# A state-space tower on eight cores: the sixth group of batch 0 multiplied by ScalarE, and two tiles in three of the weighted inputs of its fifth and seventh group made there

### What does this kernel compute?

```python
half = 0.5 * dE * A
denom = 1.0 - half
A_bar = (1.0 + half) / denom
B_bar = jnp.sqrt(dE) * B_sel[:, :, None, :] / denom
x_in = 0.5 * (x + x_prev)
Bx = B_bar * x_in[..., None]
_, all_h = lax.associative_scan(op, (A_bar, Bx), axis=1)
y = jnp.sum(C_sel[:, :, None, :] * all_h, axis=-1)
return y + D_param * x
```

### Which lines change?

BY_ACT gets group 5, so ScalarE multiplies it (after tile 18 in its list), GpSimd adds its products and VectorE doesn't accumulate it. For groups 4 and 6, GpSimd makes the third tile of w alone; ScalarE makes the other two in eight multiplications of 128x128, after its entries of tile 8 and tile 14.

```diff
-    BY_ACT = (1, 3, 8, 10, 12)
-    PRODUCTS_AT = (6, 12, 27, 33, 39)
+    BY_ACT = (1, 3, 5, 8, 10, 12)
+    PRODUCTS_AT = (6, 12, 18, 27, 33, 39)
+    W_BY_ACT, W_AT = (4, 6), (8, 14)
...
+        w_by_act = sem("w_by_act")
...
-            for half in range(2):
+            for half in range(0 if group in W_BY_ACT else 2):
                 js = slice(half * JB // 2, (half + 1) * JB // 2)
...
+            def build_w_lo(group):
+
+                b, g = divmod(group, GROUPS)
+                act.wait_ge(v_ready, TG * (group - WR + 1))
+                for j in range(JB):
+                    for nn in range(2):
+                        n = 2 * g + nn
+                        last = nc.scalar.mul(w[:, group % WR, j, nn, :], s[b][:, j, 0:P], bc[b][:, j, n:n + 1])
+                last.then_inc(w_by_act, 1)
...
                     gelu(UP_AT.index(k))
+                if tile in W_AT:
+                    build_w_lo(W_BY_ACT[W_AT.index(tile)])
                 if tile in PRODUCTS_AT:
...
-                elif r == 0:
+                elif r == 0 and group in W_BY_ACT:
+                    pe.wait_ge(w_by_act, W_BY_ACT.index(group) + 1)
+                elif r == (2 if group in W_BY_ACT else 0):
                     pe.wait_ge(w_ready, group)
```

### Where does the old version spend its time?

How to read it: one execution, slowest core, us unless ns; L and a number is a source line. 1 busy time by engine, 2 the same in 40 slices (tenths; PEclk the granted TensorE clock), 3 DMA queues, 4 the chain that set the end, 5 groups by cost and what they waited for, 6 DMA issues and landing times. The chain is left out here.

```text
span 178.6 us, 2933 instructions; the slowest of 8 cores (174.2 to 178.6 us)
## 1 busy us (share of the span) xinstructions
PE 148.1 (83%) x1021; PEld 117.3 (66%) x1021; DVE 149.1 (84%) x338; ACT 106.0 (59%) x210; POOL 106.0 (59%) x107
## 2 busy tenths in 40 slices
PE   6745999799899946899988877798998967698991
PEld 4523886468378936878877675776786866584371
DVE  6503497797999999999999999969879999995693
ACT  2010013455999699998943344897989962045850
POOL 4774024303005999949999997599999972142000
PEclk9965589999999999999999999999999999999658
DMA  2578940000000000000000000000000000100102
GB/s 38 114 166 37 172 108 0 0 0 0 4 0 0 2 0 6 2 0 0 0 4 0 0 0 4 0 0 2 4 0 2 0 4 0 44 0 4 44 0 88
DMA packets 5538, 3.78 MB, mean 21 GB/s; under 512 B 2402, under 2 KB 4948, under 8 KB 5524
## 3 DMA queue, kind: packets, MB, share of 16 engines
q1 hardware_dynamic: 4980, 3.56, 9.7%
q0 software_dynamic: 256, 0.03, 0.7%
q10 hardware_dynamic: 288, 0.01, 0.1%
HBM read 2.81 MB, written 0.79 MB: 20 GB/s over the span
## 5 line engine op out<-in xcount | busy, mean ns | idle before, releaser
L1337 PE MATMUL banks<-bidiag,w 128*128 128x129 f32 (+1 forms) x384 | 50.0, 280 | 8.2 <-DVE e L1087 7.6
L1087 DVE TENSOR_TENSOR_SCAN e<-banks,abar 128x512 f32<-128x512 f32 x48 | 56.0, 1207 | 0.3 <-PE banks L1337 0.2
L1337 PEld LDWEIGHTS banks<-bidiag,w 128*128 128x128 f32 x384 | 45.6, 191 | 11.3 <-DVE e L1087 7.2
L352 POOL TENSOR_TENSOR w<-s,bc 128x512 f32<-128x512 f32 x30 | 31.6, 1073 | 13.6 <-DVE s L1011 13.5
L732 ACT ACTIVATE abar<-xT_lo,abias_lo 128x512 f32<-128x512 f32 x32 | 22.6, 731 | 13.7 <-DVE e L1087 13.6
L1360 PE MATMUL banks<-ident,e 128*128 128x128 f32 x192 | 25.9, 277 | 5.5 <-DVE acc L1107 2.4
L1107 DVE SCALAR_TENSOR_TENSOR acc<-banks,bc,acc 128x192 f32<-128x192 f32 x80 | 27.6, 409 | 2.5 <-PE banks L1360 2.5
L1360 PEld LDWEIGHTS banks<-ident,e 128*128 128x128 f32 x192 | 20.7, 140 | 9.7 <-DVE acc L1107 4.6
L1203 PE MATMUL banks<-up 128*128 128x256 bf16 x120 | 19.5, 316 | 1.4 <-DVE wx_hi L841 1.4
L537 POOL TENSOR_TENSOR skip<-skip,prod 128x768 f32<-128x768 f32 x10 | 18.2, 1822 | 3.0 <-ACT prod L742 2.7
L1203 PEld LDWEIGHTS banks<-up 128*128 128x128 bf16 x120 | 13.0, 113 | 6.9 <-issue 2.6
(11 more groups left out here) (217 smaller groups left out, 248.8 us busy)
## 6 DMA issues: line engine op xcount, KB each, us to landing
out_h<-xn SPq DMA_DIRECT2D x4, 192.0 KB, 2.0
w2raw<-in_ffn_w2T SPq DMA_DIRECT2D x1, 576.0 KB, 6.3
vid_b<-in_var_ids SPq DMA_DIRECT2D x2, 256.0 KB, 4.6
wraw_lo<-in_ffn_w1T SPq DMA_DIRECT2D x1, 384.0 KB, 8.9
aa_row<-in_alpha_a SPq DMA_DIRECT2D x1, 384.0 KB, 6.9
wraw_hi<-in_ffn_w1T SPq DMA_DIRECT2D x1, 192.0 KB, 10.1
feat<-in_tok_table,tok_sb POOLq DMA_INDIRECT x8
aw_row<-in_alpha_w SPq DMA_DIRECT2D x1, 96.0 KB, 4.8
```

The costliest lines, as they stand in the source:

```text
L352: first = eng.tensor_tensor(w[:, slot, js, 0:2, :], s[b][:, js, 0:P].unsqueeze(2).broadcast_to([P, JB // 2, 2, P]), of_states[:, js].broad ...
L1087: nc.vector.tensor_tensor_scan(e[:, tile % ER, :], v_ps[:, tile % VR, :], abar[:, tile % AR, :], 0.0, ALU.add, ALU.mult).then_inc(scan_don ...
L1337: last = nc.tensor.matmul(v_ps[:, tile % VR, j * P:j * P + cols], w[:, group % WR, j, r, :], bidiag[:, 0:cols], start=(j == 0), stop=(j == ...
```

### How fast was the old version?

| | |
|---|---|
| time, median of 3 | 179.92 us |
| the profiled execution | 180.39 us |
| its span, slowest core | 178.6 us (cores 174.2 to 178.6) |
| busy: PE, DVE | 148.1 us (83%), 149.1 us (84%) |
| busy: ACT, POOL | 106.0 us (59%), 106.0 us (59%) |
| scans, DVE L1087 | x48, 1207 ns each, from 59.9 to 152.6 us |
| product additions, POOL L537 | x10, 1822 ns each |

### Faster or slower?

The edit cost 2.2% of the run time.

| | before | after |
|---|---|---|
| median (10 runs each) | 180.09 us | 183.83 us |
| ratio after / before | | 1.0218, 95% interval 1.0151 to 1.0285 |
| VectorE busy (slowest core) | 149.1 us | 147.1 us |
| ScalarE busy | 106.0 us | 112.5 us |
| product additions on GpSimd (L537 before, L539 after) | x10 | x12 |

The kernel became slower by 2.2%, about 3.9 us by the ratio. The ratio leaves out executions over 1.5% above the fastest of their kernel: three of the ten after the change (186.32 to 189.38 us; the other seven have a median of 183.2 us), and the profiled one, at 185.95 us, is of that kind too. To compare cores and runs, times are counted from a core's own first scan (59.95 us into the span on core 4 before, 58.42 on core 6 after).

What follows compares the result with a forecast made beforehand. The prediction took VectorE, never idle from 90 to 112 us with GpSimd nearly as full, as the bound; its wait for the merge outweighs the 2.7 us saved: 179.9 + 2.4 = 182.3 us, range 180.7 to 183.7.

Steps and rivals of the forecast that it cites:

- VectorE is saved two halves of 1.37 us: On VectorE, group 5's accumulation goes away, which taken alone would end the kernel up to 2.7 us sooner.
- GpSimd comes to the additions of group 5 no earlier than it came to the merge before: On GpSimd, w of group 8 ends at 97.6 to 98.6 us and group 5's products near 98.5; merge began at 98.58 before.
- The rival forecast: GpSimd starts group 5's additions at 94 to 95 us, merge in time, 178.0 us; faster by over 0.3% given 0.11.
- 3.73 and 1.04 us stand between that point and VectorE: Before group 6, additions and the merge's first half give VectorE skip at 102.4 to 103.4, not 100.64: 1.8 to 2.8 lost.
- I see nothing that gives it back: Behind VectorE's wait, work is as before and the rings already full, so the 2.4 us loss stays to the end.
- The new multiplications delay ScalarE's list, and cost at most 3.0 us a group: On ScalarE, eight 128x128 multiplications cost at most 8 x 0.38 = 3.0 us; group 3's products come some 2 us later.

### Why was the prediction right in its direction and too small?

The main cause of the slowdown is that VectorE waits for GpSimd's merge (the addition of acc to skip, which VectorE reads in group 6), and the merge now stands behind two additions of group 5's products, 3.73 us. Times here are counted from a core's first scan. VectorE began its accumulation of group 6 without a wait 40.7 us after the first scan before, and after a wait of 3.73 us at 43.5 in the changed kernel, on the cores whose clock stayed up. Putting the merge ahead of those additions, with every engine's work unchanged and group 5's share left out of batch 0's result, took most of the loss away (181.62 us, ratio to before 1.0047 in place of 1.0218). Giving ScalarE the products alone, with all of w on GpSimd, kept the wait and a loss: group 6 began at 43.5 us on every core, and the kernel took 183.22 us (1.022, interval 1.0071 to 1.0368).

- **VectorE is saved two halves of 1.37 us.** Right in the work, which is gone. None of it reached the end, as the wait for the merge, 3.73 us in the changed kernel, swallowed it; with the products alone moved, VectorE stood idle for 5.31 us.
- **GpSimd comes to the additions of group 5 no earlier than it came to the merge before.** Right. It came there 38.6 us after the first scan, before and after. The rival forecast, by which it would start them 4 us earlier and the merge would be in time for 178.0 us, did not happen: ScalarE's products of group 5 ended 38.5 us after the first scan (96.95 - 58.42 on core 6), as forecast. GpSimd was done with w 0.7 us sooner than before, and waited 0.63 us for them.
- **3.73 and 1.04 us stand between that point and VectorE, for a loss of 1.8 to 2.8 us, taken as 2.4.** These are the additions and the first half of the merge. The mechanism is right, and the term too small: on the cores whose clock stayed up the loss is 43.49 - 40.69 = 2.80 us. The prediction's own terms don't allow its lower end: products ready near 98.5, then 3.73 and 1.04, put VectorE at 103.3 at the earliest and not at 102.4, a loss of at least 2.6 us.
- **"I see nothing that gives it back", and nothing added to it.** Here the sum failed: it put at nothing what the change does to TensorE. The change puts two new waits into TensorE's row, for w from ScalarE (1.77 and 2.12 us), and a third of 3.80 us while VectorE stands still. On four of eight cores the clock was lower after the wait of 2.12 us, and twelve transposes took 2.48 us in place of 1.47; group 5's products, which wait for transposes, came later, and with them additions, merge and VectorE, by 1.3 to 1.8 us beyond the 2.80. After the third wait the clock was 0.50 between 105 and 110 us on core 6, and there five cores lost about 0.6 us more: the last scan of core 6 came 95.97 us after the first, 3.37 later than before, where the merge explains 2.80. With matmuls put into the three waits, all cores agreed within 0.10 us at group 6, and the last scan of the median core came 2.9 us later than before; in the changed kernel it came 3.8 us later (96.37 and 92.61 us). So in the scans of the profiled execution the merge is 2.9 us, and the clock 0.9 on the median core and up to 2.3 on the worst. The forecast was 182.3 us, and at 183.83 us the time lay just above the range, which ended at 183.7.
- **The new multiplications delay ScalarE's list, and cost at most 3.0 us a group.** Right as a bound, 2.46 us measured. The Trainium skill, "ScalarE: Activation LUTs", section "Rules for kernel authors", budgets about 0.3 us for an ACTIVATE with its bias from a pointer operand and 0.83 ns for an element; the estimate from it is 8 x (0.3 us + 128 x 0.83 ns) = 3.25 us, and the trace has less, 2.46 for the eight. But only their effect on GpSimd was weighed, and not that TensorE needs this w at the head of the group: with these multiplications alone, and group 5 still on VectorE, the kernel was 0.9% slower (182.59 us, 1.0028 to 1.0151).

What isn't shown: that filling the waits makes the whole kernel faster, and so how much of the 183.83 us is the clock's. With the waits filled it took 183.11 us, ratio 1.0227, and the interval of 1.0086 to 1.0369 contains the changed kernel's ratio. That the clock spreads the cores in the scan stretch is shown by the trace. Nor is it shown why six cores of the changed kernel took 26.0 to 26.6 us from the last scan's start to their last instruction, where the other two, and seven of eight before, took 25.2 to 25.3 us; with the waits filled, seven of eight took 25.2 to 25.3 again. This adds to what the slowest core takes.

### What carries over to other kernels?

Before work is moved off the engine that bounds a stretch, look for the next point where that engine waits for the one that receives the work. Here 2.7 us were taken off VectorE and 3.7 us put ahead of a merge that VectorE needs 2 us later, so the busy time fell and the end moved out. And count what a new wait does to TensorE: one of 2 us, harmless in the sum, halved the granted clock of what followed on four of eight cores here.

### What was not expected of the hardware?

- **The same wait lowers the clock on some cores and not on others.** After 2.12 us of TensorE idle, core 0 had a granted clock of 0.66 between 90 and 95 us and core 6 had 1.00, with the same instructions. The 0.66 is a mean of the two levels, 1.2 and 2.4 GHz; between 91.4 and 94.7 us core 0 had 0.50, the lower one. Before the change, with gaps of about 1 us at most in this stretch, the granted clock was 1.00 throughout it on all cores. The Trainium skill, "TensorE: Matmul & The Clock Gate", section "Part 1: The HAM clock gate", says that the gate follows how busy the array has been recently and that its timing doesn't start with the kernel, so that the same kernel differs from run to run. The traces agree, as far as the cores go: four fell in the changed kernel (0, 1, 3 and 4), another four with w alone on ScalarE (0, 3, 4 and 5), and all but 1 and 5 with the merge put first, each time after the same wait of 2.1 us. The kernel before has such a wait too, of 2.45 us, early in its scans: three cores (0, 1 and 2) fell to 0.50 behind it and five did not, and all eight began group 6 within 0.10 us of each other. What a fallen clock costs depends on what waits for TensorE there.
- **Apart from the clock, eight cores are alike to a tenth of a microsecond.** With TensorE kept busy, the last scan began 95.41 to 95.53 us after the first on all of them. Counted that way, one trace with eight cores separates causes that the kernel's time, whose runs reach from 177.75 to 183.97 us before the change, can't separate.
